# Batch 1's maxima in pairs, placed behind the scores of batch 0's maps

### What is the reference?

```python
scores = jnp.einsum('bshd,bthd->bhst', q, k) / jnp.sqrt(jnp.asarray(HEAD_DIM, dtype=x.dtype))
scores = jnp.where(causal, scores, -jnp.inf)
probs = jax.nn.softmax(scores, axis=-1)
out = jnp.einsum('bhst,bthd->bshd', probs, v).reshape(B, S, KEY_DIM)
```

### What does the change do?

Batch 1's maxima are ordered by a plan: steps 0 to 23 of batch 0's maps each issue one pair of heads, of tile 3 in the first eight steps, then of tile 2, then of tile 1; tile 0's eight pairs are second pairs of steps 9, 11, ..., 23. The single pairs use the two row groups that the step's scores don't use. The two maxima of a pair go to banks 6 and 7, and a pair waits until all earlier maxima have been read. The second transpositions, all on bank 6, stand at steps 10, 18, 25 and 26 for tiles 3, 2, 1 and 0. In these steps TensorE now issues scores, pairs and transposition, and then the weighted sums; before, the weighted sums came second.

```diff
--- before.py
+++ after.py
@@ -49,7 +49,23 @@
 TURNS = [(0, 0), (0, 1)] + [(k, b) for b in (0, 1) for k in (1, 2)] + [(3, 0), (3, 1)]
 
 
-TURN_LATER, MAX_STEPS = 5, STEPS + 1
+def max_plan():
+    order = [2, 0, 6, 4, 10, 8, 14, 12]
+    steps = [[("pair", 3 - step // 8, order[step % 8])] for step in range(STEPS)] + [[] for _ in range(LAST_STEP + 1 - STEPS)]
+    for n in range(8):
+        steps[9 + 2 * n].append(("pair", 0, order[n]))
+    for tile, step in ((3, 10), (2, 18), (1, 25), (0, 26)):
+        steps[step].append(("again", tile))
+    return steps
+MAX_PLAN = max_plan()
+MAX_STEPS = len(MAX_PLAN)
+PAIRS1 = [op[1:] for ops in MAX_PLAN for op in ops if op[0] == "pair"]
+AGAIN1 = [op[1] for ops in MAX_PLAN for op in ops if op[0] == "again"]
 
 OUT0, LN1, ADD1, NORM2, TURN1, INNER, EXPS, GATED, UP = 0, 6, 6, 11, 13, 17, 19, 22, 27
 LN3, ADD3, NORM4, TURN2, PREP = 28, 30, 33, 39, 41
@@ -328,15 +344,13 @@
 
             return [(a, 4 * n) for a in (0, 1) for n in range(GROUPS[l] // 4)]
 
-        MUNITS = [(i, n) for i in range(TB) for n in range(HEADS0)]
-        tile_ends = [HEADS0 * (i + 1) - 1 for i in range(TB)]
-        MAX_OPS = [op for m in range(len(MUNITS)) for op in
-                   [("max", m)] + [("turn", i) for i in range(TB - 1) if m == tile_ends[i] + TURN_LATER]] + \
-                  [("turn", TB - 1)]
-
-        def max_ops(step):
-
-            return [(k, op) for k, op in enumerate(MAX_OPS) if k * (MAX_STEPS - 1) // (len(MAX_OPS) - 1) == step]
+        MUNITS = [[(i, n) for i in range(TB) for n in range(HEADS0)],
+                  [(i, pair + h) for i, pair in PAIRS1 for h in range(2)]]
+        NMAX = len(MUNITS[0])
+        def tile_ends(b, m):
+            return all(i != MUNITS[b][m][0] for i, n in MUNITS[b][m + 1:])
 
         def turn_bank(c, n):
 
@@ -593,7 +607,7 @@
 
             def maxima(b, m, o):
 
-                i, n = MUNITS[m]
+                i, n = MUNITS[b][m]
                 g, row = slot(0, n)
                 nk = (i + 1) * P
                 pe.matmul(o[:, 0:nk], QT[row:row + 32, b, g, i * P:(i + 1) * P], KTr[row:row + 32, b, g, 0:nk],
@@ -601,7 +615,7 @@
 
             def turn_again(b, i, o):
 
-                pe.wait_ge(s_neg, b * TB + i + 1)
+                pe.wait_ge(s_neg, b * TB + (AGAIN1.index(i) if b else i) + 1)
                 for g in range(4):
                     mm = pe.transpose(o[:, g * P:(g + 1) * P], QP0[:, b, i, g * P:(g + 1) * P], ident[:, :])
                 mm.then_inc(s_rqps, 1)
@@ -641,29 +655,36 @@
                                        QT[row:row + SLOT[l], b, g, j * P:S], start=True, stop=True)
                 mm.then_inc(s_sc, 1)
 
-            def attend(l, b, beside, steps):
+            def attend(l, b, beside, steps, first=False):
 
                 for step in range(max(LAST_STEP + 1, steps)):
                     if step < STEPS:
                         scores(l, b, step)
+                    if first and step < steps:
+                        beside(step)
                     if weighs_at(step):
                         weigh(l, b, *weighs_at(step))
-                    if step < steps:
+                    if not first and step < steps:
                         beside(step)
 
             def max_beside(step):
 
-                for k, (kind, n) in max_ops(step):
-                    if k >= 2:
-                        before_kind, before_n = MAX_OPS[k - 2]
-                        if before_kind == "max":
-                            pe.wait_ge(s_mrd, len(MUNITS) + before_n + 1)
-                        else:
-                            pe.wait_ge(s_rq, TB + before_n + 1)
-                    if kind == "max":
-                        maxima(1, n, bank(6 + k % 2))
+                for op in MAX_PLAN[step]:
+                    if op[0] == "pair":
+                        p = PAIRS1.index(op[1:])
+                        before = MAX_PLAN[step - 1][-1] if op is MAX_PLAN[step][0] and step else None
+                        pe.wait_ge(s_mrd, NMAX + 2 * p)
+                        if before and before[0] == "again":
+                            pe.wait_ge(s_rq, TB + AGAIN1.index(before[1]) + 1)
+                        for h in range(2):
+                            maxima(1, 2 * p + h, bank(6 + h))
                     else:
-                        turn_again(1, n, bank(6 + k % 2))
+                        a = AGAIN1.index(op[1])
+                        pe.wait_ge(s_mrd, NMAX + 2 * sum(o[0] == "pair" for ops in MAX_PLAN[:step + 1] for o in ops))
+                        if a:
+                            pe.wait_ge(s_rq, TB + a)
+                        turn_again(1, op[1], bank(6))
 
             def after0(b, step):
 
@@ -831,8 +852,8 @@
             pe.wait_ge(s_w0, 64)
             pe.wait_ge(s_ld, 64)
             pe.wait_ge(s_rq, TB)
-            pe.wait_ge(s_mrd, len(MUNITS))
-            attend(0, 0, max_beside, MAX_STEPS)
+            pe.wait_ge(s_mrd, NMAX)
+            attend(0, 0, max_beside, MAX_STEPS, first=True)
             pe.wait_ge(s_rq, 2 * TB)
             attend(0, 1, lambda step: after0(0, step), AFTER0)
             pe.wait_ge(s_tev, 2 * NT + 2 * TB)
@@ -994,7 +1015,7 @@
                 did(sc.activation(dst, o.rearrange("p (g c) -> p g c", g=4), ACT.Copy), s_tev)
 
             def store_again(b, i, o):
-                sc.wait_ge(s_rqps, b * TB + i + 1)
+                sc.wait_ge(s_rqps, b * TB + (AGAIN1.index(i) if b else i) + 1)
                 did(sc.activation(QT[:, b, 0:4, i * P:(i + 1) * P], o.rearrange("p (g c) -> p g c", g=4), ACT.Copy), s_rq)
 
             def attend(l, b, beside, steps):
@@ -1027,9 +1048,9 @@
                     did(sc.activation(NA, NA, ACT.Exp, scale=-1.0), s_na)
 
             def max_beside(step):
-                for k, (kind, n) in max_ops(step):
-                    if kind == "turn":
-                        store_again(1, n, bank(6 + k % 2))
+                for op in MAX_PLAN[step]:
+                    if op[0] == "again":
+                        store_again(1, op[1], bank(6))
 
             def after0(b, step):
                 for r in range(TB // 2):
@@ -1271,14 +1292,14 @@
 
             def maxima(b, m, o):
 
-                i, n = MUNITS[m]
+                i, n = MUNITS[b][m]
                 nk, c = (i + 1) * P, b * TB + i
-                dv.wait_ge(s_mps, b * len(MUNITS) + m + 1)
+                dv.wait_ge(s_mps, b * NMAX + m + 1)
                 if b or m >= 2:
-                    dv.wait_ge(s_mrd, b * len(MUNITS) + m - 1)
+                    dv.wait_ge(s_mrd, b * NMAX + m - 1)
                 did(dv.tensor_tensor_reduce(MSK[m % 2][:, 0:nk], o[:, 0:nk], MASKQ[:, S - nk:S], op0=ALU.add, op1=ALU.max,
                                             scale=1.0, scalar=NEG, accum_out=mx[:, c, n:n + 1]), s_mrd)
-                if n == HEADS0 - 1:
+                if tile_ends(b, m):
 
                     qp = QP0[:, b, i, :].rearrange("p (n c) -> p n c", c=32)
                     settle()
@@ -1340,9 +1361,10 @@
                         beside(step)
 
             def max_beside(step):
-                for k, (kind, n) in max_ops(step):
-                    if kind == "max":
-                        maxima(1, n, bank(6 + k % 2))
+                for op in MAX_PLAN[step]:
+                    if op[0] == "pair":
+                        for h in range(2):
+                            maxima(1, 2 * PAIRS1.index(op[1:]) + h, bank(6 + h))
 
             def after0(b, step):
                 for r in range(TB // 2):
```

### What did one profiled run look like?

How to read it: one execution, slowest core, us unless ns; L and a number is a source line. 1 busy time by engine, 2 the same in 40 slices (tenths; PEclk the granted TensorE clock), 3 DMA queues, 4 the chain that set the end, 5 groups by cost and what they waited for, 6 DMA issues and landing times.

```text
span 649.1 us, 8792 instructions
## 1 busy us (share of the span) xinstructions
PE 485.5 (75%) x2581; PEld 308.3 (48%) x2581; DVE 340.6 (52%) x1150; ACT 235.3 (36%) x473; POOL 178.9 (28%) x275
## 2 busy tenths in 40 slices
PE   2777778888786385878728678887588999999650
PEld 1445444343434154535415434344237888887340
DVE  5355667555254565251356342535944666665475
ACT  2231115422355043453515374425104444442235
POOL 5110001211133003121202231201136555540773
PEclk9986765655878788986859697786768999999985
DMA  6000010000000000000000110079514555552443
GB/s 201 17 1 1 1 48 2 2 1 0 1 1 2 0 0 2 1 17 1 1 0 1 58 40 2 1 286 380 176 41 116 164 162 161 163 146 90 128 136 92
DMA packets 29766, 42.82 MB, mean 66 GB/s; under 512 B 3616, under 2 KB 21024, under 8 KB 29728
## 3 DMA queue, kind: packets, MB, share of 16 engines
q1 hardware_dynamic: 25120, 29.74, 13.4%
q0 software_dynamic: 4608, 12.59, 7.5%
HBM read 31.83 MB, written 10.49 MB: 65 GB/s over the span
## 4 chain that ended last, share of the span: by engine, by line
PE 58%; DVE 21%; ACT 9%; issue 7%; POOL 4%; DMA 2%; SPq 0%; DVEq 0%; ACTq 0%; POOLq 0%
PE PSUM L626 10%; PE PSUM L920 9%; PE PSUM L599 6%; PE PSUM L573 4%; PE PSUM L910 4%; PE PSUM L750 3%; PE PSUM L640 3%; DVE st L1198 2%; PE PSUM L901 2%; DVE H L1208 2%; PE PSUM L566 2%; PE PSUM L576 2%; PE PSUM L786 2%; POOL QP L555 2%; PE PSUM L767 2%
## 5 line engine op out<-in xcount | busy, mean ns | idle before, releaser
L1010 ACT ACTIVATE PR<-PSUM 128x1024 f32<-128x1024 f32 (+1 forms) x96 | 81.9, 880 | 82.9 <-PE PSUM L640 82.6
L508 POOL TENSOR_SCALAR_AFFINE_SELECT PR<-PR 128x256 f32<-128x256 f32 x128 | 52.5, 425 | 184.6 <-ACT PR L1010 184.2
L1279 DVE CUSTOM_DVE_ANT_0 XN<-PSUM,XN 128x128 f32<-128x128 f32 (+3 forms) x128 | 56.7, 488 | 38.7 <-PE PSUM L599 38.1
L545 POOL DMA_INDIRECT QP<-tokens,tok_of x64 | 60.6, 947 | 55.9 <-PE PSUM L901 36.5
L626 PE MATMUL PSUM<-PR,VA 128*32 128x256 f32 (+3 forms) x512 | 60.3, 568 | 12.2 <-DVE XT L1328 9.8
L920 PE MATMUL PSUM<-arena,QP 128*128 x256 | 67.2, 386 | 0.4 <-ACT QP L1158 0.4
L599 PE MATMUL PSUM<-KTr,QT 32*128 32x128 f32 (+3 forms) x128 | 54.0, 602 | 12.7 <-DVE mx L1279 8.7
L640 PE MATMUL PSUM<-QT,KTr 32*128 32x384 f32 (+7 forms) x256 | 52.9, 449 | 12.9 <-ACT PR L1010 10.5
L920 PEld LDWEIGHTS PSUM<-arena,QP 128*128 128x128 f32 x256 | 49.3, 194 | 7.3 <-issue 0.7
L376 POOL TENSOR_TENSOR QP<-QK,QP 128x128 f32<-128x128 f32 (+1 forms) x16 | 9.4, 589 | 151.5 <-ACT QP L369 80.4
L599 PEld LDWEIGHTS PSUM<-KTr,QT 32*128 32x128 f32 x128 | 29.1, 274 | 42.7 <-DVE mx L1279 27.1
(11 more groups left out here) (238 smaller groups left out, 827.4 us busy)
## 6 DMA issues: line engine op xcount, KB each, us to landing
arena<-in_wgu SPq DMA_DIRECT2D x4, 2048.0 KB, 15.7
expert_outputs<-QP SPq DMA_DIRECT2D x64, 128.0 KB, 2.5
arena<-in_wd SPq DMA_DIRECT2D x2, 2048.0 KB, 16.7
wq_sb<-in_wqkv SPq DMA_DIRECT2D x2, 768.0 KB, 5.3
X<-in_x SPq DMA_DIRECT2D x2, 512.0 KB, 4.2
QP<-in_wsgu SPq DMA_DIRECT2D x1, 1024.0 KB, 5.3
tokens<-XN SPq DMA_DIRECT2D x2, 512.0 KB, 13.0
QP<-tokens,tok_of POOLq DMA_INDIRECT x64, 3.0
```

The lines of the kernel that those rows point to most:

```text
L508: ins = pool.affine_select(diag, diag, [[0, 2], [1, P]], ALU.is_ge, 0.0, base=0, channel_multiplier=-1)
L545: pool.indirect_dma_start(out=XG[:, i % U, :], out_offset=None, in_=h_dram, in_offset=bass.IndirectOffsetOnAxis(ap=tok_of[:, i:i + 1], axis=0)
L1010: did(sc.activation(PR[:, n % PSLOTS, 2 * half:2 * half + 2, 0:WIDTH[chunk]], PSUM[:, 2 * half:2 * half + 2, 0:WIDTH[chunk]], ACT.Exp, sca ...
L1279: did(dv.tensor_tensor_reduce(MSK[m % 2][:, 0:nk], o[:, 0:nk], MASKQ[:, S - nk:S], op0=ALU.add, op1=ALU.max, scale=1.0, scalar=NEG, accum_ ...
```

### What were the times without the change?

| | |
|---|---|
| median of 3 runs | 649.91 us |
| profiled execution: time | 650.82 us |
| profiled execution: span | 649.1 us |
| mean granted TensorE clock | 0.793 |
| PE / PEld busy | 485.5 / 308.3 us |
| DVE / ACT / POOL busy | 340.6 / 235.3 / 178.9 us |
| chain that ended last | PE 58%, DVE 21%, ACT 9%, issue 7%, POOL 4%, DMA 2% |

### Faster or slower?

Change in run time: +1.2%.

The changed kernel takes 657.76 us (median of 10 runs, 655.66 to 659.3) against 650.05 us before (10 runs, 647.89 to 653.3). The ratio is 1.0117, with a 95% interval of 1.0095 to 1.0139: 1.2% slower, 7.7 us. In two of the experiments some runs (four of eleven with the delay, the profiled one among them, and two of ten with the sums ahead) were in a slower state at a lower clock, so the ratios go by the other runs, and the clock and stretches of the delay's trace are not read.

What follows compares the result with a forecast made beforehand. In batch 0's maps TensorE was busy but not full; where only maxima are left, a bank's round trip sets the pace. Terms 12 + 1.4 + 1.3 - 5 - 2 - 4 gave about +4 us: 654 us, range 644 to 662.

Steps and rivals of the forecast that it cites:

- The pair's wait: Batch 0's maps: second read joins the round trip, 1.58 + 0.58 = 2.16 us a pair at 512 columns; +12 us overall.
- Second transpositions: Batch 0's maps: each holds up both banks until stored, about +0.7 us, twice; one more in line at the end, +1.3 us.
- Sums and scores under the reads: Batch 0's maps: sums hide 5 us on single-pair steps, 2 us on five two-pair steps; scores under reads or beside pairs, 4.
- Pairs beside the scores in free row groups: Batch 0's maps: scores run under the reads or beside the pair in other row groups, together 4 us less.
- The clock stays at 0.50 by this count: Batch 0's maps: TensorE's granted clock stays at 0.50, as TensorE still waits in every step.

### Why was the prediction right in direction and half in size?

The forecast was a loss of about 4 us (654 us, range 644 to 662), all of it in batch 0's maps; measured were 7.7 us (657.76 us, ratio 1.0117, 1.0095 to 1.0139). Slower by over 1%, which came, had been given 0.35; within 1% had been held likelier, at 0.48. The range holds the time because it is wide: no term of the sum stands for the half that was lost behind the stage. The main cause has two parts. In the stage, a pair of maxima waits until both earlier ones are read, and what the new plan hides does not quite make up for that: 3.05 us between the medians of kernels cut at the stage's end, and 1.37 to 3.02 us in three pairs of traces. Behind the stage, in batch 1's maps, which the change does not touch, TensorE runs more of the time at the lower of its two clock levels. There 3.2 us are lost by the medians of kernels cut behind those steps, 4.96 us in the traces of those, and 4.73 us in the one pair of full traces (38.77 us at a granted clock of 0.79, after 34.04 us at 0.88).

- **The pair's wait lengthens the round trip to 2.16 us at 512 columns, 12 us over all pairs.** The mechanism was right. The trace has 2.19 us a pair. With that wait alone put into the kernel before, its stage grew by 13.46 us and the kernel by 14.0 us. With each maximum of the changed kernel waiting for its own bank again, a pair took 1.58 us, the stage 3.8 us less and the kernel 654.38 us (651.87 to 657.42), 3.4 us less by the medians. So under the new plan the wait costs the stage less than a third of what it costs in the kernel before.
- **Second transpositions, which hold both banks until they are stored, cost 0.7 us twice, and one more in line 1.3 us at the end.** That is about twice what the chain shows. After the first one (127.76 to 128.89 us) the next pair starts 0.76 us later, behind its store of 0.61 us. After the second (end at 152.55 us) two scores fill 0.72 of 0.78 us. At the stage's end one more transposition stands in the chain, with 0.63 us.
- **Sums and scores under the reads give back 5, 2 and 4 us.** The sum was about right: of 13.46 us, the stage shows 1.4 to 3.05 net. Of the reason given, the order carries little: with sums ahead of the pairs again, the cut kernel took only 1.0 us more. What hides the reads is the new plan, by which mostly one pair stands in a step and the step's scores and sums stand between a pair and the next in either order; which part of the plan (pairs a step, order of the tiles, row groups) brings how much was not separated.
- **Pairs beside the scores in free row groups.** The trace shows it where a pair does not wait: at 116.25 us two scores and a pair of 512 columns start within 0.01 us, 0.79 us each, which is what a pair alone took at 118.49 us. The Trainium skill (TensorE: Matmul & The Clock Gate, section "Part 3: Packing small matmuls — row/col tiling") says that small matmuls in different row groups run at the same time, and the trace agrees. It is worth little here, since most pairs come later than the scores: 20 times TensorE waited for VectorE's read before a pair, 26.2 us on the side of the weight loads.
- **The clock stays at 0.50 by this count.** Near enough in the stage (0.53 before; 0.56 after, with 0.61 in both stretches of 15 us from 135 to 165 us). The step that failed is the sum's end: it stopped at the last evacuation and took everything behind as unchanged. There the clock was at its upper level from 193 to 201.5 us before the change, with TensorE 7.31 us busy of 8.5. After the change it was at the upper level from 197 to 199.5 us, and then at the lower one for the gate projections, whose four matmuls of 128 columns took 1.20 us in place of 0.69.

Why the clock falls there in the changed kernel, and not before the change, is not settled. TensorE's waits ahead of the fall do not tell the kernels apart: after the change there are two, of 0.66 and 0.53 us for ScalarE's exponentials, with TensorE 1.56 us busy of 2.5 (197 to 199.5 us), and before it there are the same two, of 0.66 and 0.53 us, with the same 1.56 us busy of 2.5 (193.7 to 196.2 us), and no fall. The Trainium skill (TensorE: Matmul & The Clock Gate, section "HAM oscillation — how this bites in real kernels") tells of a matmul kernel in which TensorE's waits for a DMA between bursts send the clock down, so that the next burst begins slow. The trace agrees only in part: the fall after the change comes behind waits of 0.66 and 0.53 us, and the same waits before the change brought none.

Lateness alone is not it either: with sums ahead of the pairs the stage ends later still (4.05 us over the kernel before, cut), yet that whole kernel is only about 2.5 us slower than before (ratio 1.0039, 1.0009 to 1.0069), with the stretch behind the stage at 34.31 us; and a delay of 1.7 us at the stage's end cost between -1.0 and +2.1 us. Both kernels that issue pairs ahead of the sums lose behind the stage: the one with a wait for each bank has a stage 1.45 us shorter than before in its trace, its next stretch takes 35.69 us, and it is still 0.9% slower. So the loss goes with that order, in two kernels. But each of these kernels also reaches the unchanged stretch at another moment (its stage ends at 166.19 us with a wait for each bank, 167.60 before the change, 170.44 after it and 171.94 with the sums ahead), and the moment was moved by itself only once, by the delay. Whether the order or the moment decides was not isolated.

### What carries over to other kernels?

Two banks let one be filled while the other is read only if each launch waits for its own bank; a wait for both puts the second read into every round trip, and the price is that read's time wherever nothing else stands between the launches. Here, with such launches spread mostly one to a step, the step's other work covered most of it, with little between the two orders of issue (1.0 us). A forecast that ends with the changed stage should keep room for the granted clock of the stages behind it: time a kernel cut at the stage's end, and read more than one trace, to tell the two apart.

### What did the runs show of the hardware?

A stretch of unchanged instructions (batch 1's first half) took between 34.04 and 38.77 us in the uncut traces quoted above, with a granted clock of 0.93 to 0.79, in five kernels that differ only ahead of it. Two stretches of 2.5 us with the same instructions, the same waits (0.66 and 0.53 us) and the same 1.56 us of TensorE's busy time were followed by a fall of the clock in one kernel and by none in the other. TensorE's busy time of the stage fell from 56.97 to 46.72 us, with the two maxima of a pair side by side, while the stage grew from 65.66 to 68.03 us: busy time did not tell how far the stage had come.
